# One opening block for a gated cross-attention kernel, other scratch rows and other slots for its first keys

## What was changed

The setup block goes; its work enters the block of layer 0. Loads are issued from two queues: tokens, the query weight, the bias row and the gates from ScalarE's, the key weight, the context and the other weights from SyncE's. Weights are turned in four groups, each where it is first used. The bias row is scaled after the first two queries, and GpSimd adds it later. The scratch tensors are ordered by part and row, so that a row of eight pairs lies in one piece (8 x 1444 x 2 bytes for the keys); the query write becomes three. The first keys' first half is read in six products, each part's after that part's write, the second half in three runs as before. The second sequence is prepared in the half turn of maxima, two slots a step. In the cell stage the outputs of a unit come one slot later, right behind the scores, and in the last stage one wait is added for GpSimd. The diff, cut:

```diff
-def setup(nc, ctx, A, sh, xs):
...
-            def _(sp):
-                xs.load_ctx(sp, A, 0)
-                for n, name in enumerate(names):
-                    sp.dma_start(raw[:, n, :], A[name]).then_inc(sem["first_loaded" if n < 4 else "loaded"], 16)
-                sp.dma_start(sh.x[:, :, :], A["x"].rearrange("b s d -> s b d")).then_inc(sem["x_loaded"], 16)
-                xs.spread_ones(sp)
...
-            def _(dve):
-                xs.set_ones(nc, dve)
-                dve.wait_ge(sem["x_loaded"], 16)
-                dve.wait_ge(sem["g"], 33)
-                dve.wait_ge(sem["ident"], 13)
...
+class First:
+
+
+
+    IDENT, HEAD16, ALTERNATE, MADE = 3, 6, 8, 13
+    GROUPS = ((1, 2), (0, 1), (2, 4), (4, 8))
...
+    def load_weights(self, eng, A, k):
+        for i in range(*self.GROUPS[k]):
+            eng.dma_start(self.raw[:, i, :], A[self.names[i]]).then_inc(self.w_in[k], 16)
+
+    def load_tokens(self, eng, A):
+        eng.dma_start(self.sh.x[:, :, :], A["x"].rearrange("b s d -> s b d")).then_inc(self.x_in, 16)
+
+    def load_gates(self, eng, A):
+        for n, name in enumerate(("g_xattn", "g_ffn")):
+            eng.dma_start(self.g[:, 2 * n:2 * n + 2], A[name].partition_broadcast(P)).then_inc(self.g_in, 16)
...
+    def turn_weights(self, nc, pe, k, banks):
+        first, end = self.GROUPS[k]
+        pe.wait_ge(self.w_in[k], 16 * (end - first))
+        out = self.place_of(k, banks)
+        for i in range(first, end):
+            mm = nc.tensor.transpose(out[:, i - first, :], self.raw[:, i, :], self.sh.ident[:, :])
+        mm.then_inc(self.w_mm, 1)
+
+    def copy_weights(self, nc, act, k, banks):
+        act.wait_ge(self.w_mm, k + 1)
+        nc.scalar.copy(self.sh.cross_w[:, self.GROUPS[k][0]:self.GROUPS[k][1], :], self.place_of(k, banks)).then_inc(self.w_out, 1)
...
-        self.k_dram = [nc.dram_tensor(f"x_k_dram{r}", [PAIRS, 3, PAIR, SK], BF16).ap() for r in range(3)]
-        self.q_dram = [nc.dram_tensor(f"x_q_dram{r}", [D, 3, 2 * S], BF16).ap() for r in range(3)]
+        self.k_dram = [nc.dram_tensor(f"x_k_dram{r}", [3, PAIR, PAIRS, SK], BF16).ap() for r in range(3)]
+        self.q_dram = [nc.dram_tensor(f"x_q_dram{r}", [3, PAIR, PAIRS, 2 * S], BF16).ap() for r in range(3)]
...
-    def write_k(self, sp, n, k_parts, parts=(0, 1, 2)):
+    def write_k(self, sp, n, k_parts, parts=WHOLE_K):
 
         made = ((self.prep_out, n * 9 + 6), (self.mid_out, n * 3 + 3), (self.low_out, n * 3 + 3))
         for part in parts:
             sp.wait_ge(*made[part])
-            sp.dma_start(self.k_dram[n % 3][:, part, :, :], k_parts[:, part, :]).then_inc(self.k_written[n % 3], 16)
+            sp.dma_start(self.k_dram[n % 3][part].rearrange("r p n -> p r n"), k_parts[:, part, :]).then_inc(self.k_written[n % 3][part], 16)
+
+    def await_k_written(self, eng, n, parts=WHOLE_K):
+        for part in parts:
+            eng.wait_ge(self.k_written[n % 3][part], (n // 3 + 1) * 16)
 
     def read_k(self, sp, n, pairs, landed):
 
         for first, length in RUNS:
             sp.dma_start(self.k_st[n % 3][PAIR * first:PAIR * (first + length), pairs, :],
-                         self.k_dram[n % 3][pairs, 0:length, :, :].rearrange("p a r n -> (a r) p n")).then_inc(landed, 16)
+                         self.k_dram[n % 3][0:length, :, pairs, :].rearrange("a r p n -> (a r) (p n)")).then_inc(landed, 16)
+
+    def read_k_part(self, sp, n, part, pairs, landed):
+
+        for j, (_, k_part) in enumerate(PRODUCTS):
+            if k_part == part:
+                sp.dma_start(self.k_st[n % 3][PAIR * j:PAIR * (j + 1), pairs, :],
+                             self.k_dram[n % 3][part, :, pairs, :].rearrange("r p n -> r (p n)")).then_inc(landed, 16)
 
     def stack_q(self, sp, n):
 
@@ -342,15 +371,20 @@
 
     def write_q(self, sp, n):
         sp.wait_ge(self.q_out, n + 1)
-        sp.dma_start(self.q_dram[n % 3], self.q_par[:, :, :, :].rearrange("d a t q -> d a (t q)")).then_inc(self.q_written[n % 3], 16)
+        for part in range(3):
+            sp.dma_start(self.q_dram[n % 3][part].rearrange("r p n -> p r n"),
+                         self.q_par[:, part, :, :].rearrange("d t q -> d (t q)")).then_inc(self.q_written[n % 3], 16)
+
+    def await_q_written(self, eng, n):
+        eng.wait_ge(self.q_written[n % 3], (n // 3 + 1) * 16 * 3)
 
     def read_q(self, sp, n):
         r = n % 3
         after(sp, self.exp_mm, (n - 2) * 4 * CH)
-        sp.wait_ge(self.q_written[r], (n // 3 + 1) * 16)
+        self.await_q_written(sp, n)
         for j, (part, _) in enumerate(PRODUCTS):
             sp.dma_start(self.q_st[r][PAIR * j:PAIR * j + PAIR, :, :],
-                         self.q_dram[r][:, part, :].rearrange("(p r) n -> r p n", r=PAIR)).then_inc(self.q_in[r], 16)
+                         self.q_dram[r][part].rearrange("r p n -> r (p n)")).then_inc(self.q_in[r], 16)
 
...
         SPACED = (1, 4, 7, 10, 14, 22, 26, 30, 34)
+        RAMP_SPACED = tuple(HALF + 3 + 2 * m for m in range(PREP))
...
+        def prepared_at(b, s):
+
+            spaced = SPACED if b >= lo else RAMP_SPACED
+            return spaced.index(s) if prepares(b) and s in spaced else None
+
+        def part_at(b, s, j_first=3):
+
+            m = prepared_at(b, s)
+            return m - j_first if m is not None and j_first <= m < j_first + 3 else None
...
-            return lo <= b and b + 2 < PREPARED
+            return stacks(b)
...
-                def stack_k(n, written):
-                    if not written:
-                        xs.write_k(sp, n, k_parts)
-                    sp.wait_ge(xs.k_written[n % 3], (n // 3 + 1) * WRITES)
+                def stack_k(n):
+                    xs.write_k(sp, n, k_parts)
+                    xs.await_k_written(sp, n)
                     xs.read_k(sp, n, slice(0, PAIRS), xs.k_in[n % 3])
 
                 def turn(b):
                     if b + 3 < PREPARED and stacks(b):
                         sp.wait_ge(xs.prep_out, (b + 2) * PREP + 3)
                         xs.load_ctx(sp, A, b + 3)
-                    first = b == -1
-                    if first:
-                        xs.write_q(sp, 1)
-                        xs.write_k(sp, 1, k_parts)
-                        xs.read_q(sp, 1)
-                    elif b + 2 < hi:
+                    if b + 2 < hi:
                         xs.stack_q(sp, b + 2)
                     if stacks(b):
-                        stack_k(b + 2, written=first)
+                        stack_k(b + 2)
 
                 def stack_first_k():
 
+                    halves = slice(0, PAIRS // 2), slice(PAIRS // 2, PAIRS)
                     xs.write_k(sp, 0, k_parts, (0, 1))
-                    xs.write_q(sp, 0)
+                    xs.await_k_written(sp, 0, (0,))
+                    xs.read_k_part(sp, 0, 0, halves[0], xs.half_in)
                     xs.write_k(sp, 0, k_parts, (2,))
-                    xs.read_q(sp, 0)
-                    sp.wait_ge(xs.k_written[0], WRITES)
-                    xs.read_k(sp, 0, slice(0, PAIRS // 2), xs.half_in)
-                    xs.read_k(sp, 0, slice(PAIRS // 2, PAIRS), xs.k_in[0])
+                    for part in (1, 2):
+                        xs.await_k_written(sp, 0, (part,))
+                        xs.read_k_part(sp, 0, part, halves[0], xs.half_in)
+                    xs.load_ctx(sp, A, 1)
+                    xs.read_k(sp, 0, halves[1], xs.k_in[0])
 
                 if layer == 0:
-                    sp.wait_ge(xs.prep_out, 3)
-                    xs.load_ctx(sp, A, 1)
+                    first.load_weights(sp, A, 0)
+                    xs.load_ctx(sp, A, 0)
+                    first.load_weights(sp, A, 2)
+                    first.load_weights(sp, A, 3)
+                    xs.spread_ones(sp)
...
                 if layer == 0:
-                    for n in range(2):
-                        for m in range(4):
-                            prep(n, m)
-                            if m == 2 and n == 1:
-                                xn_transpose(1)
-                        if n == 0:
-                            pe.wait_ge(once, ONCE)
-                            xn_transpose(0)
-                            prep(0, 4)
-                        q_product(n)
-                        for m in range(5 if n == 0 else 4, PREP):
-                            prep(n, m)
+                    pe.wait_ge(first.made, first.IDENT)
+                    first.turn_weights(nc, pe, 0, weight_banks)
+                    for m in range(3):
+                        prep(0, m)
+                    pe.wait_ge(once, ONCE)
+                    xn_transpose(0)
+                    first.turn_weights(nc, pe, 1, weight_banks)
+                    pe.wait_ge(first.w_out, 1)
+                    prep(0, 3)
+                    pe.wait_ge(first.w_out, 2)
+                    q_product(0)
+                    first.turn_weights(nc, pe, 2, weight_banks)
+                    prep(0, 4)
+                    prep(0, 5)
```

(187 more changed lines are left out.)

## What the kernel has to compute

```python
x = x + tanh(g_xattn[0]) * L0_xattn(layernorm(x), ctx, ...)        # layer 0: cross-attention, no mask
x = x + tanh(g_ffn[0])   * L0_ffn(layernorm(x), ...)               # six cells of attention
x = x + tanh(g_xattn[1]) * L1_xattn(layernorm(x), ctx, mask, ...)  # layer 1: the same, masked
x = x + tanh(g_ffn[1])   * L1_ffn(layernorm(x), ...)               # attention and eight experts
# cross-attention: x [32,100,128], ctx [32,1444,128], 16 heads of 8
q = x1 @ wq.T; k = x2 @ wk.T; v = x2 @ wv.T
out = softmax(q k^T * 8**-0.5) v; out = out @ wo.T + bo            # bo in layer 0 alone
```

## Baseline

| | us |
|---|---|
| median of three runs (range) | 729.23 (727.87 to 729.72) |
| the profiled execution's own time | 727.11 |
| span of the page's core | 725.6 |
| busy: TensorE / VectorE / ScalarE / GpSimd | 622.0 / 465.0 / 392.5 / 139.6 |
| granted TensorE clock, 50 to 60 and 60 to 70 us | 0.50 and 0.51 |
| granted TensorE clock, 70 to 80 us | 1.00 |
| TensorE busy, 300 to 340 us (in the cell stage) | 36.55 of 40 |

### Profiler output for the unedited kernel

The page is one execution under the profiler, slowest core; times in us unless marked ns, Lnnn a source line. Parts: engine busy times, 40 slices in busy tenths (PEclk is TensorE's granted clock), DMA queues, the critical chain, the costliest instruction groups (busy, mean ns, idle before and its releaser), DMA issues. The chain is left out here.

```text
span 725.6 us, 14423 instructions; the slowest of 8 cores (723.3 to 725.6 us)
## 1 busy us (share of the span) xinstructions
PE 622.0 (86%) x5125; PEld 383.3 (53%) x5125; DVE 465.0 (64%) x1366; ACT 392.5 (54%) x1003; POOL 139.6 (19%) x197
## 2 busy tenths in 40 slices
PE   3669899999998789999973799999999974996996
PEld 2434455555554467666651255555555533663875
DVE  2558778879783477777775877787777707564122
ACT  2322667667677366666650066666666651782431
POOL 1220100101011166666650001010000004400000
PEclk9765899999999899999985589999999995996998
DMA  4397739168484600000002022713900007000000
GB/s 103 105 152 169 127 97 155 39 132 181 112 135 95 99 2 1 1 2 1 1 1 68 5 63 60 141 13 87 141 12 1 3 1 229 4 1 1 1 1 11
DMA packets 32166, 46.36 MB, mean 64 GB/s; under 512 B 11726, under 2 KB 19030, under 8 KB 32096
## 3 DMA queue, kind: packets, MB, share of 16 engines
q1 hardware_dynamic: 31808, 45.45, 30.8%
q10 hardware_dynamic: 288, 0.00, 0.0%
HBM read 34.74 MB, written 10.31 MB: 62 GB/s over the span
## 5 line engine op out<-in xcount | busy, mean ns | idle before, releaser
L849 ACT ACTIVATE x_probs<-x_exp_ps 128x400 f32<-128x400 f32 (+1 forms) x384 | 184.0, 506 | 99.0 <-PE x_exp_ps L720 92.5
L694 PE MATMUL x_max_ps<-x_k_st,x_q_st 96*100 96x512 bf16 (+1 forms) x384 | 158.7, 425 | 20.5 <-DMA x_q_st<-x_q_dram 11.3
L900 DVE CUSTOM_DVE_ANT_0 x_piece_masked<-x_max_ps,x_mask_q 100x512 bf16<-100x512 f32 (+1 forms) x192 | 118.8, 656 | 38.7 <-PE x_max_ps L694 35.3
L720 PE MATMUL x_exp_ps<-x_q_st,x_k_st 102*128 102x200 bf16 (+1 forms) x768 | 131.1, 254 | 7.4 <-ACT x_probs L849 5.4
L903 DVE TENSOR_REDUCE x_max_parts<-x_max_ps 100x1 f32<-100x512 f32 (+1 forms) x192 | 115.8, 652 | 33.2 <-PE x_max_ps L694 30.8
L720 PEld LDWEIGHTS x_exp_ps<-x_q_st,x_k_st 102*128 102x128 bf16 (+1 forms) x768 | 70.5, 101 | 65.9 <-ACT x_probs L849 22.3
L694 PEld LDWEIGHTS x_max_ps<-x_k_st,x_q_st 96*100 96x100 bf16 x384 | 49.9, 130 | 75.8 <-issue 28.1
L734 PE MATMUL x_o_ps<-x_probs,x_v 128*18 128x200 f32 x1536 | 84.6, 338 | 1.5 <-ACT x_probs L849 1.5
L716 PE MATMUL x_exp_ps<-x_mask_k,ident_bf 128*128 128x400 bf16 x192 | 65.5, 341 | 3.7 <-ACT x_probs L849 3.7
L613 POOL TENSOR_TENSOR x_k_parts<-x_k_rest,x_k_parts 128x512 bf16<-128x512 f32 (+1 forms) x24 | 26.8, 1122 | 151.7 <-ACT x_k_parts L834 151.7
L840 ACT ACTIVATE x_q_st<-x_misc,row_side 6x400 bf16<-6x400 f32 x32 | 17.1, 579 | 62.7 <-PE x_misc L702 62.7
(11 more groups left out here) (254 smaller groups left out, 984.0 us busy)
## 6 DMA issues: line engine op xcount, KB each, us to landing
x_k_dram<-x_k_parts SPq DMA_DIRECT2D x24, 361.0 KB
x_k_st<-x_k_dram SPq DMA_DIRECT2D x7, 1083.0 KB, 12.1
x_ctx_raw<-in_ctx SPq DMA_DIRECT2D x8, 704.0 KB
x_k_st<-x_k_dram SPq DMA_DIRECT2D x7, 722.0 KB, 15.8
x_k_st<-x_k_dram SPq DMA_DIRECT2D x9, 361.0 KB, 17.0
x_q_st<-x_q_dram SPq DMA_DIRECT2D x48, 50.0 KB, 2.2
moe_w<-in_L_ffn_w SPq DMA_DIRECT2D x1, 2048.0 KB, 11.0
x_q_dram<-x_q_par SPq DMA_DIRECT2D x8, 150.0 KB, 2.1
```

The costliest lines, as they stand in the source:

```text
L694: nc.tensor.matmul(max_ps[i % 3][0:S, 0:w], q_st[r][0:SPLIT, h // 2, (h % 2) * S:(h % 2) * S + S], k_st[r][0:SPLIT, h // 2, c0:c0 + w], st ...
L720: mm = nc.tensor.matmul(out[:, t * 2 * S:(t + 1) * 2 * S], k_st[r][0:FOLD, pair0 + t, ch * P:ch * P + k], q_st[r][0:FOLD, pair0 + t, :], s ...
L849: nc.scalar.activation(probs[i % (2 * GROUP)][0:k, :], exp_ps[i % 2][0:k, 0:4 * S], ACT.Exp, scale=SCALE).then_inc(xs.exp_out, 1)
L900: nc.vector.tensor_tensor_reduce(piece_masked[:, i % 2, 0:w], piece, mask_q[:, c0:c0 + w], 1.0, LEAST, ALU.add, ALU.max, max_parts[:, h, j ...
```

## A guess before measuring

Transfers and waits were taken to set the opening's time, and TensorE, over 90% busy, the cell stage's. From 729.2 us, minus 13 for the opening and minus 8 for the cell stage gave 708, range 699 to 719 in 8 of 10 cases.

## Measured

Change in run time: -2.2%.

The changed kernel takes 711.78 us in the median of four runs (711.09 to 713.24), against 728.55 us (727.52 to 729.72) before, measured beside it: a ratio of 0.9776, 95% interval 0.9758 to 0.9794, or 16.8 us less. The profiled execution took 711.09 us by its own time; the span of its slowest core is 709.2 us.

A forecast was written before the change was run, and what follows sets the result against it.

The forecast's parts named there:

- The opening: Before layer 0's first exponential: first maximum some 20 us earlier, less 7 us charged for the second preparation, net minus 13.
- The first maximum: Opening of layer 0: predicted near 28 us instead of 48.55, some 20 us earlier.
- The estimate: Opening: last key part's write near 19 us, then the row's 16.7 us to first maximum, less second preparation's traffic and query reads.
- The price of the second preparation in the maxima's slots: Between first maximum and first exponential product: nine added steps, partly absorbed by gaps under the reductions, charged 7 us.
- the 9 to 15 us: TensorE work that the second preparation's nine steps add between first maximum and first exponential product.
- its two durations: Matmul step of the second keys' preparation: 1.96 us at the low clock, 1.05 us at the high one.
- The cell stage: TensorE waits 11.2 us, 24 times, for copied turned probabilities; a slot more removes this, most of it counting: minus 8.
- The start of layer 1: The 11.3 us wait for the queries stays: three writes to issue instead of one, cheaper reads.
- cheaper reads: Start of layer 1: query reads cost less, set against three writes instead of one; the 11.3 us wait stays.
- The wide rows: Wider scratch rows change nothing where matmuls already cover the transfers.

## Looking back

### Why the prediction landed on the time, and where its sum was wrong

The forecast was 708 us in a range of 699 to 719, and 711.78 was measured. The direction and the size held, but that the total came so close is luck, since the errors in the sum cancel: it had 13 us from the opening and 8 us from the cell stage, and nothing from the last stage. Measured by the starts of the stages it was 0.1 from the opening, 11.6 from the cell stage and 7.1 from the last, less 1.7 in layer 1.

The main cause of the measured gain is two small edits outside the opening. First, in the cell stage the outputs run a slot later, behind the scores. TensorE's 11.2 us of waits for the copied probabilities fell to 0.7 us, and the stage from 138.5 to 126.9 us. Second, in the last stage GpSimd waits for the second group's tokens before going on with its key products, so that two scalings on VectorE take 0.93 us instead of 7.87, and TensorE's 6.4 us wait for them is gone. With that single line put into the old kernel the time fell by 6.7 us, with the later outputs alone by 8.6 us (interval 4 to 13), and with both alone to 714.65 us, ratio 0.9802 (0.9741 to 0.9863). That interval holds the changed kernel's 0.9776, and in the profile the cell stage then starts at 242.73 us, the changed kernel's at 242.83; the cores' spans have a median of 705.9 us against 707.5.

Point by point:

- **The opening, forecast minus 13.** This is the step that failed. It ended the sum at the first exponential, as if all behind it would shift as a whole. The first exponential did come 8.0 us earlier. But moving the second sequence's preparation behind the first maximum left its keys where they were: their writes were handed to the queue at 57.75 us (43.92 before), their reads at 67.23 us (67.51 before) and their first maximum ran at 86.16 us (84.92 before). The maxima run half a turn ahead of the exponentials, so TensorE met that date with the first turn half done and stood 9.1 us, 6.3 to 9.8 us over the cores. That the whole lead was lost in this one wait was shown by reading the second keys in two halves: the wait went, the cell stage started 8.9 us earlier, and the kernel took 705.03 us, by the ratios 8.4 us less than the changed kernel.
- **The first maximum, forecast near 28 us.** It came at 36.8 to 39.8 us, so before anything was given back the lead was 10.9 us and not 20. The estimate put the last key part's write near 19 us, when the part was indeed ready (GpSimd ended at 18.8 us), but the queue's engine first waited for part one to land and handed that write over at 26.43 us; from there to the first maximum it then took 13.0 us where the estimate left 9. The order was not the only limit: with that write put first, the queries, in flight beside the keys, landed later, the first maximum came at 45.8 to 48.2 us, and the kernel took 719.62 us.
- **The price of the second preparation in the maxima's slots, forecast 7 us.** It was 2.8 us: 17.8 us from first maximum to first exponential became 20.7. The nine steps took 9.4 us of TensorE in all, the low end of the 9 to 15 us weighed in the forecast (nine times the longer of its two durations would be 17.6, not 15), and the gaps under VectorE's reductions took most of it in. The key product there took 1.02 us at 47.7 us, the shorter of the two durations: the clock did rise, to 0.91 to 1.00 over the cores from 50 to 60 us, where it was 0.50 before.
- **The cell stage, forecast minus 8 because a slot more takes the waits away.** The mechanism held, the size was 11.6: the waits were given back in full.
- **The start of layer 1, forecast unchanged.** It became 1.1 us longer. The three query writes need 3.6 us from their hand-over to the reads' hand-over, the single one needed 2.0; the reads, up to the first maximum behind them, need 4.5 instead of 4.8 (medians over the cores). So the forecast's cheaper reads are there, but don't pay for the writes. Behind it layer 1 is another 0.6 us longer, and the cause of that stays open: it is as long with the old rows for the keys (205.9 us), and back at 205.1 without the opening's part of the change.
- **The wide rows, forecast to change nothing.** Right for the keys: with the old rows the kernel took 711.74 us, the cell stage started at 243.40 us instead of 242.83, and the second keys' reads landed 11 to 18 us after their issue either way.
- **The last stage, not in the sum.** The added wait was in the diff and was not priced, although the profile before had two scalings of 7.87 us where their like took 0.60, and TensorE waiting behind them. It is worth 7 us, more than the opening.

### What to carry to other kernels

When the start of a pipeline is pulled forward, price the second round as well as the first: write down when each later input is handed to the queue and when it is first needed, for the gain ends at the first input whose date hasn't moved. When two tasks share an opening, a transfer put first can put another back, so take the wait's releaser again after every reordering. And price every line of a diff, also a single wait on an engine that isn't the bottleneck: it can free another engine's path.

### What the runs showed of the hardware

Two VectorE scalings of 100x128 f32 took 7.87 us together while GpSimd ran sixteen products of 7.67 us in all, and 0.93 us when GpSimd had only two in hand. In the first case it was the first scaling that stood, 7.61 us, and the second took 0.33. The Trainium skill, page SBUF — State Buffer, section "Who interferes with whom", says that the two engines share a pair of SBUF ports, that a VectorE `tensor_scalar` can need that pair, and that the one that issues second blocks until the first is finished. The trace agrees that VectorE was held and not slowed a little: one scaling took the whole delay. But the hold did not end with one GpSimd instruction of about 0.48 us (7.67 over 16): it lasted as long as the row of them, and here the measurement decides. That the ports are the reason is the Trainium skill's account; the runs show that the hold comes and goes with GpSimd's row.

In the opening the transfers of two queues held each other up: advancing one of the keys' writes from 26.43 us into the batch at 15.57 us moved the hand-over of the queries' reads from 28.45 to 34.88 us (28 to 29 us over the cores, then 31 to 35), though they are issued from another engine's queue.
